# First attention of a sandwich layer on eight cores: value products in paired 64-row halves, filling products in bursts of four, reciprocal and guard spread by DRAM transfers

## The diff under test

- The value product of a key tile, one product of 128 rows a head, becomes two of 64 rows. The upper half of the array takes one head while the lower half takes the other; a second pass, one step later, exchanges them. Two key tiles are taken together, so that an even step has the first pass of two tiles and an odd step the second.
- The filling jobs lose their single products: a job of eight products is issued as two bursts of four. The norm products (N) write 128 columns of the array in place of 16. The V jobs are spread over five pairs of heads (3, 3, 4, 4, 2) in place of four with 4 each.
- The reciprocal row sums go to DRAM and come back broadcast to all partitions by two DMAs, in place of four products B for a pair; the guard's maxima likewise, in place of a diagonal product G. The last pair keeps its products B. VectorE normalises a pair in steps 17 to 23 of the next one, with an operand in SBUF.
- The copy of a finished block stands one step later in VectorE's order (kt 1). Some semaphores are merged or renamed to stay within their number.

```diff
+    el2d = np.zeros((128, ELW), dtype=f8)
+    el2d[0:64, 14] = 1.0
+    el2d[64:128, 15] = 1.0
+    out["el2d"] = cast(el2d)
...
+V_COUNT = (3, 3, 4, 4, 2)
+SQUARED = 4
 
 
 def dense_jobs(p):
 
-    K = [("K", p + 1, u) for u in range(8)] if p < 7 else []
-    V = [("V", p, 4 * p + i) for i in range(4)] if p < 4 else []
-    R = [("B", p - 1, g) for g in range(4)] if p else []
...
-            if job[0] == "K" and job[2] == 7 and k == 7:
+    v0 = sum(V_COUNT[:p])
+    V = [("V", p, i) for i in range(v0, v0 + V_COUNT[p])] if p < 5 else []
+    K = [("K", p + 1, u) for u in range(8)]
+    N = [("N", p + 1, 0)]
+    if p < 4:
+        return K + V[0:1] + N + V[1:]
+    return V + K + N
...
+def bank_of(job):
+    return 6 + JOB_AT[job] % 2
+def fill_steps():
+    out = [{s: [] for s in range(64)} for p in range(8)]
+    for p in range(7):
+        todo = [(job, half) for job in dense_jobs(p) for half in range(2)]
+        last, n, squared = 58 if p < 4 else 50, 0, 99
+        for s in range(64):
+            if n == len(todo) or n * last >= len(todo) * (s + 1):
+                continue
+            if todo[n][0][0] == "N" and s < squared + SQUARED:
+                continue
+            out[p][s].append(todo[n])
+            if todo[n][0] == ("K", p + 1, 7):
                 squared = s
-            if job[0] == "N" and k == 7:
-                normed = s
-    s = last
-    while given < len(todo):
-        out[s].append((todo[given][0], todo[given][1]))
-        given += 1
-        s += given % 2
-    out[normed + 2].append((("G", p + 1, 0), 0))
+            n += 1
+        assert n == len(todo), (p, n)
...
+BOUND_AT = {p: min(JOB_END[("N", p + 1, 0)][1] + 7, 61) for p in range(7)}
...
+    def guard_sync(sp, P):
+        sp.wait_ge(S("g_nm").h, S("g_nm").at(P))
+        sp.dma_start(out=b.gd, in_=nm[:]).then_inc(S("st_row").h, S("st_row").tick(("bound", P), 16))
+        sp.wait_ge(S("st_row").h, S("st_row").at(("bound", P)))
+        if P > 1:
+            sp.wait_ge(S("g_b2").h, S("g_b2").at(P - 1))
+        sp.dma_start(out=gb[:], in_=b.gd.rearrange("f o -> o f").broadcast_to([128, 16])).then_inc(
+            S("ld_gd").h, S("ld_gd").tick(P, 16))
+    def recip_sync(sp, P):
+        sp.wait_ge(S("rsum").h, S("rsum").at(P))
+        sp.dma_start(out=b.rd, in_=rec8[:]).then_inc(S("st_row").h, S("st_row").tick(("sums", P), 16))
+        sp.wait_ge(S("st_row").h, S("st_row").at(("sums", P)))
+        if P:
+            sp.wait_ge(S("o_nrm").h, S("o_nrm").at((P - 1, 3)))
+        for ph in range(2):
+            sp.dma_start(out=rbc[64 * ph:64 * ph + 64, :, :],
+                         in_=b.rd[ph:8:2, :].unsqueeze(0).broadcast_to([64, 4, QB])).then_inc(
+                S("ld_rec").h, S("ld_rec").tick(P, 16))
...
+            if qb == 3 and p < 7:
+                guard_sync(sp, p + 1)
...
+            if qb == 3:
+                recip_sync(sp, p)
...
-    def av_tensor(pe, blk, k):
+    def av_rows(pe, blk, k, cross, start, stop):
         p, gi = blk // 4, blk * 16 + k
-        pe.wait_ge(S("p_exp").h, S("p_exp").at(gi))
-        if k == 0:
+        for ph in range(2):
+            r0, head = 64 * ph, ph ^ cross
+            mm = pe.matmul(pb[:, 4 + head, :], vTM[r0:r0 + 64, p, k, head:head + 2, :].rearrange("p a d -> p (a d)"),
+                           pt[r0:r0 + 64, 2 * (gi % 5) + head, :], start=start, stop=stop, tile_position=(r0, 0))
+        return mm
+    def av_first(pe, blk, i):
+        pe.wait_ge(S("p_exp").h, S("p_exp").at(blk * 16 + 2 * i + 1))
+        if i == 0:
             if blk:
                 pe.wait_ge(S("t_cp").h, S("t_cp").at(blk - 1))
-            if blk == 0:
+            else:
                 pe.wait_ge(S("v_ones").h, S("v_ones").at("dense"))
-            if blk == 16:
-                pe.wait_ge(S("v2_ev").h, S("v2_ev").at(15))
-        for ph in range(2):
-            mm = pe.matmul(pb[:, 4 + ph, :], vTM[:, p, k, ph:ph + 2, :].rearrange("p a d -> p (a d)"),
-                           pt[:, 2 * (gi % 5) + ph, :], start=(k == 0), stop=(k == 15))
-        mm.then_inc(S("av_mm").h, S("av_mm").tick(gi))
-
-    def bank_of(job):
-        return 6 + JOB_AT[job] % 2
+        if blk == 16:
+            pe.wait_ge(S("v2_ev").h, S("v2_ev").at(2 * i + 1))
+        av_rows(pe, blk, 2 * i, i % 2, i == 0, False)
+        av_rows(pe, blk, 2 * i + 1, i % 2, False, False).then_inc(S("av_half").h, S("av_half").tick((blk, i)))
+    def av_second(pe, blk, i):
+        pe.wait_ge(S("av_half").h, S("av_half").at((blk, i)))
+        av_rows(pe, blk, 2 * i, 1 - i % 2, False, False)
+        S("av_mm").after[blk * 16 + 2 * i] = S("av_mm").n + 1
+        av_rows(pe, blk, 2 * i + 1, 1 - i % 2, False, i == 7).then_inc(
+            S("av_mm").h, S("av_mm").tick(blk * 16 + 2 * i + 1))
...
+    def job_half(pe, job, half):
         kind, P, i = job
-        bank = bank_of(job)
-        if k == 0:
+        out = pb[:, bank_of(job), :]
+        if half == 0:
             bank_free(pe, job)
-        if kind == "K":
-            j, qb = divmod(i, 4)
-            if i == 0 and k == 0:
+            if kind == "K" and i == 0:
                 pe.wait_ge(S("ld_wqk%d" % (P % 2)).h, S("ld_wqk%d" % (P % 2)).at(P))
-            mm = pe.matmul(pb[:, bank, :], wqk[:, P % 2, j, k, :], hT[:, k, qb * QB:(qb + 1) * QB],
-                           start=(k == 0), stop=(k == 7))
-            if k == 7:
-                mm.then_inc(S("qk_mm").h, S("qk_mm").tick((P, i)))
-        elif kind == "V":
-            if i == 0 and k == 0:
+            elif kind == "V" and i == 0:
                 pe.wait_ge(S("ld_wv1").h, S("ld_wv1").at(1))
-            mm = pe.matmul(pb[:, bank, :], hT[:, k, i * 128:i * 128 + 128], b.wv1[:, k, :],
-                           start=(k == 0), stop=(k == 7))
-            if k == 7:
...
-                S("gb_mm").h, S("gb_mm").tick(P))
+        for k in range(4 * half, 4 * half + 4):
+            if kind == "K":
+                j, qb = divmod(i, 4)
+                mm = pe.matmul(out, wqk[:, P % 2, j, k, :], hT[:, k, qb * QB:(qb + 1) * QB],
+                               start=(k == 0), stop=(k == 7))
+                if k == 7:
+                    mm.then_inc(S("qk_mm").h, S("qk_mm").tick((P, i)))
+            elif kind == "V":
+                mm = pe.matmul(out, hT[:, k, i * 128:i * 128 + 128], b.wv1[:, k, :], start=(k == 0), stop=(k == 7))
+                if k == 7:
+                    mm.then_inc(S("v2_mm").h, S("v2_mm").tick(i))
+            else:
+                pe.wait_ge(S("kq_sq").h, S("kq_sq").at((P, k)))
+                pe.matmul(out, b.c_el2d[:, 14 - 2 * k:142 - 2 * k], b.cast[:, k, 0:512],
+                          start=(k == 0), stop=(k == 7)).then_inc(S("gn_mm").h, S("gn_mm").tick(P))
...
+            if kt == 0 and blk:
+                av_first(pe, blk - 1, 7)
             if gi < LAST:
                 s_tensor(pe, gi + 1)
-            if kt == 2:
-                for job, k in FILL[p][s]:
-                    job_tensor(pe, job, k)
-            for db, k in av_steps(kt):
-                if blk + db >= 0:
-                    av_tensor(pe, blk + db, k)
-            if kt != 2:
-                for job, k in FILL[p][s]:
-                    job_tensor(pe, job, k)
+            if kt >= 2 and kt % 2 == 0:
+                av_first(pe, blk, kt // 2 - 1)
+            elif kt >= 3:
+                av_second(pe, blk, kt // 2 - 1)
+            for job, half in FILL[p][s]:
+                job_half(pe, job, half)
+            if kt == 0 and blk:
+                av_second(pe, blk - 1, 7)
+            if p == 7 and s in (26, 42, 58):
+                last_b_main(pe, s // 16 - 1)
...
+        ve.wait_ge(S("ld_rec").h, S("ld_rec").at(p))
         ve.wait_ge(S("t_cp").h, S("t_cp").at(blk))
         for ph in range(2):
             r0 = 64 * ph
             ve.tensor_tensor(oT[r0:r0 + 64, p, g * QB:(g + 1) * QB], tq[r0:r0 + 64, blk % 6, ph, :],
-                             pb[r0:r0 + 64, bank, :], ALU.mult).then_inc(S("o_nrm").h, S("o_nrm").tick((p, g)))
+                             rbc[r0:r0 + 64, g, :], ALU.mult).then_inc(S("o_nrm").h, S("o_nrm").tick((p, g)))
...
+    def bound_vector(ve, P):
+        ve.wait_ge(S("ld_gd").h, S("ld_gd").at(P))
+        ve.reduce_max(mk[:], gb[:, 0:8], axis=AX.X).then_inc(S("g_mk").h, S("g_mk").tick(P))
+        ve.reduce_max(mq[:], gb[:, 8:16].rearrange("p (a c) -> p a c", c=2), axis=AX.X).then_inc(
+            S("g_mk").h, S("g_mk").tick(P))
+        ve.wait_ge(S("g_mk").h, S("g_mk").at(P))
+        ve.tensor_scalar(b2[:], mq[:], mk[:, 0:1], 1e-12, ALU.mult, ALU.max).then_inc(S("g_b2").h, S("g_b2").tick(P))
...
+            if kt == 1 and blk:
                 t_vector(ve, blk - 1)
             if blk in (17, 19, 21, 23) and kt in (5, 11):
                 centre_vector(ve, blk - 17 + kt // 10)
             if p == 7 and s >= 16 and kt == 6:
                 rlast_vector(ve, s // 16 - 1)
-            if p and s == 4:
+            if p and s == 6:
```

(116 more changed lines are left out.)

43 lines of the change are left out of this document (6 added, 37 removed), and 4 rows, old and new, of the table NAMES.

## The computation

```python
def attn(x, qkv_w, qkv_b, proj_w, proj_b):       # x: one sequence a core, 16 heads of 64
    qkv = einsum('bsd,ed->bse', x, qkv_w) + qkv_b
    q, k, v = split and transpose to (b, h, s, 64)
    scores = einsum('bhqe,bhke->bhqk', q, k) / sqrt(64)
    out = einsum('bhqk,bhke->bhqe', softmax(scores, -1), v)
    return einsum('bsd,ed->bse', merge(out), proj_w) + proj_b

def reference(x, ...):
    x = x + layernorm(attn(layernorm(x), ...))
    x = x + layernorm(ffn(layernorm(x), ...))    # depth 2: local attention (window 512) and gated FFN
    return x
```

## Baseline

| what | value |
|---|---|
| time before, median of 3 runs | 2245.45 us (2238.42 to 2263.63) |
| profiled execution, slowest core (its own time is its span) | 2235.7 us |
| spans of the 8 cores in it | 2229.6 to 2235.7 us |
| mean granted TensorE clock | 0.980 to 0.983 |
| TensorE busy | 2086.1 us (93%) |
| VectorE busy | 1045.2 us (47%) |
| ScalarE busy | 1110.8 us (50%) |
| GpSimd busy | 107.9 us (5%) |
| exponentials of the dense attention (L855) | 553.2 us in 512, 51.9 us idle before them, 49.4 of it on the scores (L745) |
| scores (L745), first and last start | 86.6 and 694.9 us |

### Profiler output for the unedited kernel

The page is one execution under the profiler, slowest core; times in us unless marked ns, Lnnn a source line. Parts: engine busy times, 40 slices in busy tenths (PEclk is TensorE's granted clock), DMA queues, the critical chain, the costliest instruction groups (busy, mean ns, idle before and its releaser), DMA issues. The chain is left out here.

```text
span 2235.7 us, 30235 instructions; the slowest of 8 cores (2229.6 to 2235.7 us)
## 1 busy us (share of the span) xinstructions
PE 2086.1 (93%) x9956; PEld 827.3 (37%) x9956; DVE 1045.2 (47%) x1590; ACT 1110.8 (50%) x1247; POOL 107.9 (5%) x183
## 2 busy tenths in 40 slices
PE   5999999999999888998999999998888999999994
PEld 2323223222223333333444444443333444444442
DVE  6323333434355777676225322137668423535436
ACT  3688888999996546664212011005666322123211
POOL 1000000000000000000000011000000000001111
PEclk9999999999999999999999999999999999999997
DMA  9000000010042710002463367340001244547744
GB/s 217 10 10 1 10 11 6 24 48 20 1 132 48 207 38 1 1 7 42 75 103 55 66 113 121 50 93 6 1 1 29 51 78 82 94 77 122 111 77 76
DMA packets 46020, 129.44 MB, mean 58 GB/s; under 512 B 11936, under 2 KB 12192, under 8 KB 44720
## 3 DMA queue, kind: packets, MB, share of 16 engines
q0 software_dynamic: 29248, 90.52, 24.9%
q1 hardware_dynamic: 16624, 36.99, 5.0%
HBM read 193.29 MB, written 17.30 MB: 94 GB/s over the span
## 5 line engine op out<-in xcount | busy, mean ns | idle before, releaser
L855 ACT ACTIVATE arena<-ps,negb 128x1024 bf16<-128x1024 f32 x512 | 553.2, 1116 | 51.9 <-PE ps L745 49.4
L2231 ACT ACTIVATE arena<-ps,s_b1i 128x512 bf16<-128x512 f32 x168 | 115.4, 687 | 440.6 <-PE ps L2049 439.6
L2045 PE MATMUL ps<-arena 128*128 128x512 bf16 x1408 | 332.3, 379 | 1.0 <-DVE arena L2352 1.0
L2352 DVE SCALAR_TENSOR_TENSOR arena<-ps,s_b1i,arena 128x512 bf16<-128x512 f32 (+1 forms) x176 | 132.1, 750 | 405.3 <-ACT arena L2231 399.6
L2049 PE MATMUL ps<-arena 128*128 128x512 bf16 x1344 | 317.5, 379 | 0.0
L2068 PE MATMUL ps<-arena 128*128 128x512 bf16 x1408 | 305.5, 379 | 2.1 <-DVE arena L2352 2.1
L761 PE MATMUL ps<-arena 128*128 128x512 bf16 x1022 | 304.0, 384 | 1.5 <-DVE arena L865 1.0
L745 PE MATMUL ps<-x_res 64*128 64x512 bf16 x1024 | 199.8, 386 | 10.7 <-ACT arena L855 7.0
L2068 PEld LDWEIGHTS ps<-arena 128*128 128x128 bf16 x1408 | 137.4, 98 | 169.1 <-issue 3.8
L2045 PEld LDWEIGHTS ps<-arena 128*128 128x128 bf16 x1408 | 137.4, 98 | 168.1 <-issue 3.8
L2049 PEld LDWEIGHTS ps<-arena 128*128 128x128 bf16 x1344 | 131.5, 98 | 158.6
(11 more groups left out here) (263 smaller groups left out, 2021.9 us busy)
## 6 DMA issues: line engine op xcount, KB each, us to landing
arena<-w1t POOLq DMA_DIRECT2D x84, 512.0 KB, 5.5
arena<-w2t POOLq DMA_DIRECT2D x32, 704.0 KB, 6.6
yT<-x_res SPq DMA_DIRECT2D x8, 1024.0 KB, 6.9
yT<-x_res POOLq DMA_DIRECT2D x28, 256.0 KB, 7.8
arena<-xq SPq DMA_DIRECT2D x3, 2048.0 KB, 16.2
arena<-wkvh POOLq DMA_DIRECT2D x12, 512.0 KB, 8.2
x_res<-xq SPq DMA_DIRECT2D x5, 1024.0 KB, 10.4
x_res<-wqk POOLq DMA_DIRECT2D x8, 512.0 KB, 5.7
```

Of the source, the lines that this page charges most:

```text
L855: sc.activation(pt[:, sl:sl + 2, :], pb[:, 2 * (gi % 2):2 * (gi % 2) + 2, :], AF.Exp, bias=negb[:, gi // 16:gi // 16 + 1], scale=0.125).th ...
L2045: mm = pe.matmul(pb[:, sg, :], w1b[jp][:, ci, 0:128], xh[:, sg, ci, :], start=(ci == 0), stop=(ci == 7))
L2231: sc.activation(gel[:, sg, :], pb[:, 2 + sg, :], AF.Gelu, bias=b.s_b1i[:, l, 2 * j + 1:2 * j + 2]).then_inc(S("gelu").h, S("gelu").tick((l ...
L2352: ve.scalar_tensor_tensor(G[0:n, j, o:o + QB], pb[0:n, sg, :], b.s_b1i[0:n, l, 2 * j:2 * j + 1], gel[0:n, sg, :], ALU.add, ALU.mult).then_inc(
```

## Timing with the edit

New time over old: 1.0383, so slower.

| | before | after |
|---|---|---|
| time, median | 2242.69 us (4 runs) | 2396.95 us (4 runs, 2320.28 to 2555.33) |
| ratio, 95% interval | 1 | 1.0383 [1.0319, 1.0447] |
| profiled execution, slowest core | 2235.7 us | 2318.6 us |
| granted clock, mean of the profiled core | 0.980 | 0.964 |

The change made the kernel 3.8% slower. In two of the four runs after, at least one die ran at a lower clock throughout; every ratio here compares undisturbed runs only (after the change 2320.28 and 2333.83 us), and where one die had the lower clock in a profile, a core of the other is read.

The account below looks back on a forecast made before the run. TensorE was taken to bound all but the last pair of heads, with a ScalarE floor near 1.0 us a step. Pairs sum to 550 us, plus 8 for waits: 558 of 608, a gain of 50; 2195 us, between 2172 and 2232.

Parts of the forecast that it names:

- some ten steps of room: Dense attention: the DRAM trips have about ten steps to spare and stay off the path; no duration in us given.
- The prices of the products: Dense attention, TensorE: about 0.215 us a product or half-row score pair, about 0.1 more per passage between 64-row and 128-row products.
- The strongest way to a slower end: Half-row value products: unhidden weight loads, 0.1 us for each of 1024 slots, about 2280 us; slower by over 1% had 0.07.
- The sum: Dense attention: all pairs of heads add up to 550 us, with an estimated 8 for waits about 558 of 608.
- 8 us for all unevenness: Dense attention: estimated 8 us for waiting for the block copy and for uneven bursts against two score buffers.
- predicted at 69.5 us: Dense attention, pairs 0 to 3: lower end of 69.5 to 71.5 us each, with 24 or 26 bursts in 58 steps.
- predicted at 71.5: Dense attention, pairs 0 to 3: upper end of 69.5 to 71.5 us each, at 1.08 to 1.12 us a step.
- pairs predicted at 67: Dense attention, pairs 5 and 6: 67 us each.
- ScalarE's 1.0 us: Dense attention: ScalarE's floor near 1.0 us a step, some 66 us a pair with the guard.
- two passages in each of 512 steps: Dense attention, TensorE: two passages between 64-row and 128-row products a step cost 0.2 us, over 100 us in 512 steps.

## Afterwards

### Why the prediction was wrong

**The main cause.** The prediction gave the two DRAM trips "some ten steps of room" and kept them off the path. The guard's trip was on it. The maximum norms that bound the exponent (the guard) went to DRAM and back. ScalarE needs the new bound for the next pair and takes it in program order, ahead of exponentials that do not need it; it waited 66.8 us in seven waits (0.7 us before). TensorE, idle too in each of these waits, came back at half clock, and the mean clock of the dense attention was 0.94 and not 1.00. With the guard's product on TensorE put back and all else of the change kept, the ratio to the kernel before fell from 1.0383 to 1.0045 [0.9984, 1.0107] and the dense attention from 692 to 617 us: 75 of the 85 us that this stage had lost on the profiled cores (607 before). The trip alone, added to the kernel before, made it 1.0199 [1.0114, 1.0283] times as long, with the stage at 662 us. So taking the trip out and putting it in alone both show it as the cause, though it cost less in the old order of products.

**Why the trip did not fit.** The prediction gave it no duration and had no row behind it. In pair 1 ScalarE stood at the bound 8.0 us after the maxima were ready; the bound reached it 14.6 us after them. The parts of the trip were 6.0 us before SyncE issued the store (it stood in order behind the wait for the block copy and the moves of the sums), 4.2 us to the issue of the load, and 3.8 us to VectorE's next step. In pair 6 four loads of x of 1 MB each stood ahead of it, the load was issued 15.7 us after the store, and ScalarE waited 20 us. With only the guard's two transfers moved one block ahead in SyncE's order, the waits fell from 66.8 to 15.3 us and the ratio to 1.0084 [1.0022, 1.0146]. The other trip, of the reciprocal row sums, did stay off the path: VectorE never waited for it before the 56 products that use it. What it costs by its place among SyncE's transfers was not tried by itself. The Trainium skill, "DMA: Bandwidth & Descriptors", section "Anatomy of one DMA", puts the fixed cost of a transfer at about 2.0 us, most of it the receipt of the write; it describes the software path. The trace has 3.1 to 3.8 us (median 3.3) from issue to landing for the seven 8 KB loads on SyncE's hardware queue here, and the measurement decides.

**The clock.** The prediction took full clock throughout, as the kernel before had it. That held wherever nothing stalled: 1.00 in pairs 1 to 6 with the guard's product. It was not the new mix of products that lowered it, it was the idle time. The granted clock stood at half for 75 us of the changed kernel's profiled core, but in some 43 us of that TensorE was still idle and lost nothing. In the other 32 us it had products to run at half speed, an estimated 16 us at most. The waits themselves are 62 us of the 75 us that the stage gained when they went (66.8 less 4.6), which leaves about 13 for the clock. That both numbers are 75 is chance.

**The prices of the products were right.** Four half-row value products take 0.43 us, about what two whole ones did (0.44); the step from scores to values fell from 0.33 to 0.23 us where nothing waits. The strongest way to a slower end that the prediction named, weight loads of the half-row value products that are not hidden (0.1 us more for each of 1024 pairs of products), did not happen. (Its 2280 us does not follow from its terms either: 1024 times 0.1 us on top of 2195 give 2297.) The Trainium skill, "TensorEngine Tiling (Array Packing)", section "Key Properties", says that a change of tiling mode drains TensorE, and the trace agrees as far as each passage between 64-row and 128-row products costs time, about 0.1 us (0.54 us from four half-row products to the burst behind them, where the products alone take 0.43).

**The sum was wrong even without the trip.** The prediction had 558 us for the dense attention from 608. Without the trip it took 617. The step that failed here is that mean rates were added up, with 8 us for all unevenness, as though an engine could make up for a long step (one with a burst of four filling products) in a short one. The scores have two pairs of banks, so TensorE cannot get more than one step ahead. The timeline of the kernel with the guard's product shows one such pair of steps (pair 2):

```profile
265.09 3.12 ACT L857 ACTIVATE arena<-ps,negb 128x1024 bf16<-128x1024 f32 x3 [0.25 <-PE ps L743]
265.20 0.38 PE L743 MATMUL ps<-x_res 64*128 64x512 bf16 x2
265.41 0.59 PE L752 MATMUL ps<-arena 64*128 64x512 bf16 x4
266.35 0.39 PE L743 MATMUL ps<-x_res 64*128 64x512 bf16 x2 [0.34 <-ACT arena L857]
266.56 0.61 PE L752 MATMUL ps<-arena 64*128 64x512 bf16 x4
267.10 1.04 PE L804 MATMUL ps<-x_res 128*128 128x512 bf16 x4
268.07 0.39 PE L743 MATMUL ps<-x_res 64*128 64x512 bf16 x2
...
268.62 2.12 ACT L857 ACTIVATE arena<-ps,negb 128x1024 bf16<-128x1024 f32 x2 [0.41 <-PE ps L743]
```

In the step without a burst TensorE waits 0.34 us for ScalarE; in the step with one, 1.72 us from scores to scores, ScalarE runs dry and waits 0.41 us for TensorE. Both engines wait in turn: over the dense attention ScalarE 74.4 us for scores, TensorE 38.0 us for exponentials and 22.4 us for the block copy. In the kernel before these were 49.4, 7.0 and 1.0 us. So much of the time that the passages between product kinds had taken was turned into waits. A pair that was predicted at 69.5 us takes 80.7, one predicted at 71.5 takes 77.6, pairs predicted at 67 take 76.0 and 76.5. An estimate that counts each step at the longer of the two engines comes nearer for the last two: 18 steps with a burst exceed ScalarE's 1.0 us by 0.7 each, 13 us on top of 66, 79 in all.

**How much each part is worth.** With the block's last value products and its copy moved ahead of the filling work, the dense attention went from 615 to 604 us on one core, and the ratio to the kernel before from 1.0045 to 0.9990 [0.9946, 1.0034]. With bursts of two products in place of four, the last pairs with filling work, where TensorE has the most room, gained 1 to 2 us each and the two fullest lost 3.5 each; the stage took 617 us as before, ratio 1.0094 [1.0074, 1.0114]. The same estimate has 36 steps of 1.28 us for those last pairs, 10 us on top of 66; they took 75.0 and 74.9. With whole value products in place of halves the dense attention took 626 us in place of 617 in one profiled execution each: the halves are worth some 9 us, where two passages in each of 512 steps had been priced at over 100. That kernel with whole products also took 19 us longer in this stage than the kernel before (626 against 607), so the bursts of four, the wider norm products and the reciprocals' trip together cost more than the halves gave back; which of them does was not tried, so this part of the cause stays open. What remains between 604 and the predicted 558 was not isolated. Three candidates stand in the trace and were not tried by themselves: the second pass of the values waits for the end of the first (0.32 us from scores to it in place of 0.23, where no burst lies between); at a block's start a first pass now stands ahead of the next scores, so that the exponential behind is late (1.23 to 1.34 us between a block's first two exponentials in the last pair, which has no filling work, against 1.00 before, though before a later step of most blocks took about 1.2); and in the last pair VectorE stood 9.75 us for a load of x that its order puts ahead of the block copy, which held TensorE for 4.2 us and left it at half clock.

### To carry over

Cost a trip through DRAM from the moment when its data are ready, not from its issue: what does the issuing engine wait for by then, and which large loads stand ahead of it in the queue? An engine that takes the result in program order should ask for it only where it is needed; here each wait that idled TensorE for 5.6 us and more was also paid in clock. Where two engines wait for each other through two buffers, as here, count steps, longest first, and not means: a step that is too long for one engine was not made up by the short ones beside it.

### What was not expected of the hardware

- After a wait of 6.3 us TensorE's granted clock was 0.5, and the four half-row products that take 0.61 us by the profile took 1.09. Seven such waits (5.6 to 21.0 us of TensorE) went with 75 us at half clock on the profiled core, some 32 us of it behind the waits.
- Storing 64 bytes and reading them back broadcast to 128 partitions took 8.0 to 8.1 us from the issue of the store to the reader's first instruction, once as 4.2 and 3.8 us, once as 1.4 and 6.7; behind loads of x it took 19 us (681.17 to 700.27).
